# Attention softmax: the row maximum as the bias of eight exponentials, in place of a subtraction on GpSimd and one exponential

## The diff under test

GpSimd no longer subtracts. VectorE multiplies the maximum by -1/16, and ScalarE takes the exponential head by head, with that head's column as the bias. The row maximum also waits for the exponential of two batches before, which reads the same buffer.

```diff
@@ gpsimd
-            def subtract_max(b):
-                gp.wait_ge(at_mx, b + 1)
-                gp.tensor_tensor(sx[b % 2], sx[b % 2], mx[b % 2].unsqueeze(2).to_broadcast([S, H, S]),
-                                 ALU.subtract).then_inc(at_sub, 1)
-
-            batches({"sub": subtract_max, "weights": weight_sums}, [("sub", SCORE_LAG), ("weights", 0)])
+            batches({"weights": weight_sums}, [("weights", 0)])
@@ scalar
             def exps(b):
                 act.wait_ge(at_sub, b + 1)
                 wait(act, at_pTps, b - 1)
-                act.activation(pr[b % 2], sx[b % 2], ACT.Exp, scale=1.0 / D ** 0.5).then_inc(at_p, 1)
+                for h in range(H):
+                    ins = act.activation(pr[b % 2][:, h], sx[b % 2][:, h], ACT.Exp, bias=mx[b % 2][:, h:h + 1],
+                                         scale=1.0 / D ** 0.5)
+                ins.then_inc(at_p, 1)
@@ vector
             def row_max(b):
                 dve.wait_ge(at_s, b + 1)
+                wait(dve, at_p, b - 1)
                 dve.tensor_reduce(mx[b % 2], sx[b % 2], AX.X, ALU.max).then_inc(at_mx, 1)
+                dve.wait_ge(at_mx, b + 1)
+                dve.tensor_scalar(mx[b % 2], mx[b % 2], -1.0 / D ** 0.5, None, ALU.mult).then_inc(at_sub, 1)
```

## What the kernel has to compute

```python
q = xh @ Wq + bq
k = xh @ Wk + bk
v = xh @ Wv + bv
p = pe @ Wp
content = jnp.einsum('bqhd,bkhd->bhqk', q + u_bias, k)
pos_score = jnp.einsum('bqhd,khd->bhqk', q + v_bias, p)
pos_score = _rel_shift(pos_score)
score = (content + pos_score) / jnp.sqrt(jnp.float32(e))     # e = 256
attn = jax.nn.softmax(score, axis=-1)
ctx = jnp.einsum('bhqk,bkhd->bqhd', attn, v).reshape(b, s, e)
return ctx @ Wo + bo
```

## Where the time went without the edit

| what | before |
|---|---|
| time, median of 3 | 777.66 us |
| profiled execution: its own time, its span | 774.07 us, 772.2 us |
| PE busy | 612.4 us (79%) |
| DVE busy | 389.8 us (50%) |
| ACT busy | 251.9 us (33%) |
| POOL busy | 146.7 us (19%) |
| subtraction on POOL, L585, x32 | 38.6 us |
| 160 to 200 us: PE, DVE, ACT, POOL busy | 36.17, 21.75, 20.32, 8.73 us |
| 160 to 200 us: granted TensorE clock | 1.00 |

### Its profile

The page is one execution under the profiler, slowest core; times in us unless marked ns, Lnnn a source line. Parts: engine busy times, 40 slices in busy tenths (PEclk is TensorE's granted clock), DMA queues, the critical chain, the costliest instruction groups (busy, mean ns, idle before and its releaser), DMA issues.

```text
span 772.2 us, 11888 instructions
## 1 busy us (share of the span) xinstructions
PE 612.4 (79%) x3936; PEld 489.1 (63%) x3936; DVE 389.8 (50%) x888; ACT 251.9 (33%) x565; POOL 146.7 (19%) x178
## 2 busy tenths in 40 slices
PE   4975789888988719989997479978309999999992
PEld 3743467666667506767775346658308999999991
DVE  5375665556565397888887752254301222222223
ACT  0054345544444217654553132134101221221220
POOL 2020222121222723012112320002360000000065
PEclk9986789999999668999999668765558999999996
DMA  9600233322332700000000170000164555555544
GB/s 344 211 0 8 51 60 60 57 57 54 57 58 44 325 16 0 1 1 1 1 0 1 40 287 1 0 0 1 53 239 137 191 170 186 191 166 189 191 117 157
DMA packets 55333, 71.94 MB, mean 93 GB/s; under 512 B 39900, under 2 KB 47742, under 8 KB 50016
## 3 DMA queue, kind: packets, MB, share of 16 engines
q1 hardware_dynamic: 53000, 65.22, 27.2%
q0 software_dynamic: 1920, 5.51, 2.2%
q10 hardware_dynamic: 360, 0.52, 0.2%
HBM read 52.54 MB, written 18.70 MB: 92 GB/s over the span
## 4 chain that ended last, share of the span: by engine, by line
PE 58%; DVE 17%; issue 10%; POOL 6%; ACT 4%; DMA 3%; DVEq 1%; SPq 0%; ACTq 0%; POOLq 0%
PE ps L1811 10%; PE ps L1822 9%; PE ps L1548 4%; DVE tm L1100 3%; PE ps L1439 3%; PE ps L1602 3%; PE ps L1540 3%; PE ps L1559 2%; PE ps L1508 2%; POOL hT L674 2%; POOL sorted_rows L661 2%; PE ps L1563 2%; PE ps L1768 2%; PE ps L1531 2%; PE ps L1686 2%
## 5 line engine op out<-in xcount | busy, mean ns | idle before, releaser
L1811 PEld LDWEIGHTS ps<-yT,moe_w 128*128 128x128 f32 x768 | 91.8, 196 | 2.9 <-issue 1.7
L1811 PE MATMUL ps<-yT,moe_w 128*128 128x128 f32 x768 | 92.2, 280 | 1.1 <-ACT yT L886 1.1
L1822 PE MATMUL ps<-moe_w,yT 128*128 x384 | 86.7, 379 | 0.0
L1822 PEld LDWEIGHTS ps<-moe_w,yT 128*128 128x128 f32 x384 | 71.2, 190 | 8.7
L1396 DVE TENSOR_SCALAR yT<-ps,yT 128x128 f32<-128x128 f32 x96 | 27.0, 344 | 88.5 <-PE ps L1811 88.5
L1602 PE MATMUL ps<-tm,moe_w 128*128 128x272 f32 x288 | 71.2, 392 | 0.5 <-DVE tm L1159 0.5
L585 POOL TENSOR_TENSOR moe_w<-moe_w 68x544 f32<-68x544 f32 x32 | 38.6, 1206 | 136.1 <-DVE moe_w L1084 136.1
L886 ACT ACTIVATE yT<-ps 128x256 f32<-128x256 f32 x24 | 9.2, 384 | 167.2 <-PE ps L1800 167.2
L1602 PEld LDWEIGHTS ps<-tm,moe_w 128*128 128x128 f32 x288 | 53.1, 189 | 11.1 <-DVE tm L1159 0.7
L674 POOL DMA_INDIRECT hT<-sorted_out,posu x17 | 16.1, 948 | 164.9 <-DMA sorted_out<-yT 160.0
L1405 DVE TENSOR_TENSOR yT<-ps,wi 128x256 f32<-128x256 f32 x24 | 10.2, 425 | 63.9 <-PE ps L1822 63.9
(11 more groups left out here) (216 smaller groups left out, 1142.6 us busy)
## 6 DMA issues: line engine op xcount, KB each, us to landing
moe_w<-in_moe_w SPq DMA_DIRECT2D x32, 1024.0 KB, 4.9
shift<-moe_w SPq DMA_DIRECT2D x32, 146.6 KB
moe_w<-shift SPq DMA_DIRECT2D x32, 144.5 KB
moe_w<-in_patches SPq DMA_DIRECT2D x4, 864.0 KB, 12.0
sorted_rows<-moe_w SPq DMA_DIRECT2D x3, 1024.0 KB, 9.9
sorted_out<-moe_w SPq DMA_DIRECT2D x3, 1024.0 KB, 11.4
yT<-sorted_rows SPq DMA_DIRECT2D x24, 128.0 KB, 2.2
sorted_out<-yT SPq DMA_DIRECT2D x24, 128.0 KB, 1.8
```

The source lines that it names most:

```text
L1811: ins = pe.matmul(ps[:, 2 * (i % 2) + j // 4, j % 4 * P:(j % 4 + 1) * P], w1[i % W1_BUFS][:, c * FF + j * P:c * FF + (j + 1) * P], xT[i % ...
L1822: ins = pe.matmul(ps[:, 4 + i % 2, 0:D], hid[i % 2][:, j], moe_w[:, bass.ds(e * WE + C * FF + j * D, D)], start=(j == 0), stop=(j == FJ - 1))
```

## A guess before measuring

The prediction took TensorE as the bound in the first attention's steady part. It summed 1.55 us for each of some seven groups, 11 us, and 1 to 2 us in the last batches to about 12 us: 789.5 us, range 782 to 799.

## On the chip

New time over old: 1.0279, so slower.

The changed kernel took 798.54 us (median of four runs, 794.07 to 805.19) against 776.39 us for the kernel before on the same chip: 1.0279 times as long, 95% interval 1.0188 to 1.037. The profiled execution took 799.73 us, with a span of 797.9 us.

The account below looks back on a forecast made before the run.

Parts of the forecast that it names:

- TensorE is the bound: Steady part of the first attention: TensorE limits the kernel, 36.17 of 40 us busy at a granted clock of 1.00.
- the removed subtraction gives nothing back in the steady part: GpSimd's subtraction was nearly always hidden: it delayed the exponential 2.1 us in eight batches, and TensorE not at all there.
- The price of one short exponential: On ScalarE, a 68-column exponential with bias costs about 0.2 us, eight about 1.75 us, 1.1 to 1.2 us more per batch.
- The way to no slowdown: Small exponentials 0.12 us apart, 0.3 us paid a group, GpSimd's absence returning 2 us: 778 us; within 1% had chance 0.17.
- the step behind the q evacuation: Step of each group of four where TensorE already waited 0.58 us for the exponential: all of the 1.15 us is paid.
- the next step pays 0.4 us: Step after the one behind the q evacuation: 1.37 us of room against 1.8 us, so 0.4 us is paid.
- Some seven full groups: First attention's loop: some seven full groups of four batches each pay 1.55 us, together 11 us.
- VectorE's extra multiplication is hidden in the loop: VectorE's added small multiplication comes behind the maximum and should be hidden.
- the last batches cost 1 to 2 us: Last batches of the first attention, where steps are shorter: 1 to 2 us added to the 11 us of full groups.

## Review

### Why the prediction was right in its direction and short in its size

The prediction said 789.5 us, some 12 us more than before; the measured difference was 22 us, 798.5 us against 776.4 us, at the upper edge of its range of 782 to 799 us. The main cause is what it named: eight exponentials of 68 columns take 2.04 us on ScalarE where one of 544 columns took 0.65 us, and in one step of each group of four batches, right behind the evacuation of the q projection, TensorE waits 1.96 us for them instead of 0.58 us. With ScalarE's order turned round, so that the exponentials come ahead of that evacuation, the same eight exponentials took 781.0 us instead of 798.5 us, and a group 21.47 us instead of 23.15 us.

In the profiled executions the span grew by 25.7 us. Of these, 9.5 us are longer steps of the loop at full clock, which is what the prediction had put at 12 us; 4.8 us are steps of the loop at a low clock, behind two of the six waits of 1.96 us; and 11.4 us lie in front of the loop and behind it, nearly all in stages whose instructions did not change. The range held the result, but more than half of the loss in the profile lay outside everything that the sum counted, so that it did was luck as much as reasoning.

Point by point:

- **That TensorE is the bound, and that the removed subtraction gives nothing back in the steady part, was right.** The subtraction's 38.6 us of GpSimd were hidden. With one exponential in place of eight and still no subtraction on GpSimd, a group took 21.86 us against 21.77 us before.
- **The price of one short exponential was too low.** The prediction took 0.2 us from one start to the next and 1.75 us for eight; measured were 0.243 us and 2.04 us. It scaled that distance down from two 272-column evacuations of PSUM with a bias, started 0.38 us apart, so the bias was in it. Its slope of 0.93 ns a column came from two instructions that differ in more than their columns: one reads PSUM, the other SBUF and is an exponential. Between the two lengths of exponential with a bias the slope is 0.85 ns ((744 - 342) / 476), which makes the distance 0.21 us. For the rest, an exponential of 272 columns would take 514 ns by that slope (an estimate), and the evacuations took 480 to 488 ns, so they were a cheaper kind of instruction. Whether the source or the function makes that difference is not shown.
- **What the bias costs.** It adds 90 to 93 ns to an instruction whatever its length: 654 to 744 ns at 544 columns, 249 to 342 ns at 68. One instruction pays it once, eight pay it eight times, and in the loop that was 0.74 us of the 1.38 us by which the wait grew: one exponential without a bias left TensorE waiting 0.58 us, eight without a bias 1.22 us, and eight with a bias 1.96 us. The Trainium skill, page "ScalarE: Activation LUTs", section "What ACT_TABLE_LOAD costs", gives 186 ns plus 0.833 ns a column without pointer operands, about 93 ns for each of them, and an overlap of about 93 ns between neighbours. By that, as an estimate, 68 columns take 243 ns without and 336 ns with the bias, and eight with the bias take 2.04 us. The trace agrees, with 249 ns, 342 ns and 2.04 us.
- **The way to no slowdown did not come about.** It needed the short exponentials 0.12 us apart; they were 0.243 us apart, and 0.15 us even without a bias.
- **That the step behind the q evacuation pays the whole difference was right**, 1.37 us measured against 1.15 us predicted.
- **That the next step pays 0.4 us was wrong in effect.** It did become 0.50 us longer, but the step after it became 0.51 us shorter. There TensorE waits for the k evacuation on VectorE, and this wait shrank from 0.69 to 0.17 us. The k evacuation had not moved with the late transposes. A group lost 1.37 us where the prediction had 1.55 us, so two errors nearly cancelled.
- **"Some seven full groups" was too many.** The wait of 1.96 us came six times, and the first of them hardly shows at full clock: the two steps up to it took 11.86 us against 11.71 us, as the kernel before ran there partly at the low clock. Ahead of the last eight batches the groups cost 7.5 us at full clock (five times 1.37 us and 0.65 us at the start of the loop), where the prediction had 11 us.
- **That VectorE's extra multiplication is hidden in the loop was right.** Added idly to the kernel before, it left a group at 21.76 us.
- **That the last batches cost 1 to 2 us was right.** The last eight steps took 37.7 us where they had taken 35.7 us.
- **What the sum left out is the granted clock.** It counted only waits in the loop, and put the clock at nothing without a reason. The step behind the first wait of 1.96 us took 7.40 us instead of the 4.64 us of a steady group, and the next one 0.36 us more than in a steady group; the granted clock from 100 to 120 us was 0.83 where it had been 0.98. The step behind the fifth such wait took 5.82 us instead of 4.64 us, with four matmuls in 2.05 us instead of 1.09 us, and the one after it 0.47 us more. Together these steps make 4.8 us. Outside the loop, TensorE had a granted clock of 0.54 instead of 1.00 between 42 and 48 us, in and around the layer normalisation ahead of the attention, and 0.72 instead of 0.84 over 42 us of the second attention, which took 7.9 us more, at unchanged instructions.

What brings the clock down in the unchanged stages is not settled. Ahead of the attention it cannot be the work of the change, as none of it had run by then: the first step in which the two kernels differ came more than 20 us after the attention's start. It isn't the missing subtraction on GpSimd (an idle one in its place left 779.1 us), nor GpSimd's earlier clearing and diagonals (the kernel before with these alone took 775.7 us, as before). VectorE's wait and small multiplication, added idly to the kernel before, went with 782.1 us against 775.7 us, although the loop was no longer: there the feed-forward stage had 0.91 to 0.96 in place of 1.00. But the kernel before with eight exponentials and no bias, which had no such multiplication, lost 5.0 us in that same stage. In the four kernels with the multiplication and a bias in the exponential the start of the attention was late as well. So which stage loses differs from kernel to kernel, each by one profile, and nothing in the traces ties the one to the other. Single executions of one kernel differ too: 25 of the kernel before on one chip took 773.1 to 785.4 us, at a granted clock of 0.881 to 0.861 over the whole.

Against the 12 us predicted stand 9.5 us of longer steps at full clock in the loop. That part of the sum was sound, though made of a price too low and groups too many; it had no term for the remaining 12 to 13 of the 22 us.

### What to carry to other kernels

Before splitting one ScalarE instruction into several to get a bias per part, price the start-to-start distance of the short form with its bias operand, here 0.243 us each, and not the work in columns. Then look at where the longer run stands in the engine's order: at 37% busy ScalarE had ample room, and what cost the time was one deadline in four steps; moving the run ahead of an evacuation that was not urgent gave 17.5 us back. And allow for several microseconds in stages that the change does not touch: here they moved by 3 to 6 us between kernels with nearly equal loops, and by 11 us for the change itself.

### What the runs showed of the hardware

- A bias from a tensor costs ScalarE 90 to 93 ns per instruction, and it is not hidden between neighbours: 654 to 744 ns at 544 columns, 249 to 342 ns at 68, and the distance of back-to-back 68-column exponentials was 0.15 us without and 0.243 us with it.
- Of six waits of 1.96 us on TensorE in one loop, two were followed by a stretch at the lower of its two clocks, 1.2 GHz: once for about 3 us (four 276-column matmuls in 2.05 us instead of 1.09 us) and once for about 6 us. Four were not. In the profiles of the other eight kernels, whose waits for the exponentials behind the q evacuation were 1.22 us or less, the granted clock was 1.00 from 108 to 220 us.
- Four kernels whose attention loops, from the first to the last transposes, were at most 1 us longer than that of the kernel before took 3 to 6 us more in the whole, and their profiles show a lower granted clock in unchanged stages. All four profiled kernels with both the multiplication on VectorE and a bias in the exponential began the attention at 66.8 to 67.2 us, the five others at 64.2 to 64.7 us; none of them had run a changed instruction by then. The Trainium skill, page "TensorE: Matmul & The Clock Gate", section "What's actually happening", says that how much of a kernel's start runs at the low clock depends on the phase of the clock gate and varies from run to run. No run here shows whether one kernel's start varies so, as there is one profile of each; between the kernels the starts fell into these two groups.
